# Keys and values of the last cross attention from stored 16-bit halves

**Profile.** How to read it: one execution, slowest core, us unless ns; L and a number is a source line. 1 busy time by engine, 2 the same in 40 slices (tenths; PEclk the granted TensorE clock), 3 DMA queues, 4 the chain that set the end, 5 groups by cost and what they waited for, 6 DMA issues and landing times. The chain is left out here.

```text
span 1940.2 us, 33833 instructions
## 1 busy us (share of the span) xinstructions
PE 1778.8 (92%) x13068; PEld 994.9 (51%) x13068; DVE 1407.3 (73%) x2377; ACT 1061.8 (55%) x1720; POOL 704.2 (36%) x784
## 2 busy tenths in 40 slices
PE   8999999889999999789999899689999999999786
PEld 4787577668888888433333555212222222223354
DVE  1524788757777776777777478888999999995663
ACT  1221555535555555236667333167788888887542
POOL 0554976025555554242331124304141212111442
PEclk9999999989999999878999999679999999999998
DMA  5134888476666664441110457402210101000000
GB/s 192 45 106 145 306 300 291 184 269 254 252 257 253 253 255 165 131 131 26 35 30 15 141 142 217 124 10 70 83 36 18 35 18 36 18 19 1 25 12 33
DMA packets 108563, 239.31 MB, mean 123 GB/s; under 512 B 28666, under 2 KB 79390, under 8 KB 104928
## 3 DMA queue, kind: packets, MB, share of 16 engines
q1 hardware_dynamic: 81444, 198.11, 29.1%
q0 software_dynamic: 24848, 36.95, 7.1%
q10 hardware_dynamic: 2112, 2.10, 0.3%
HBM read 180.77 MB, written 55.74 MB: 122 GB/s over the span
## 5 line engine op out<-in xcount | busy, mean ns | idle before, releaser
L2051 DVE TENSOR_REDUCE Eh_maxima<-Eh_max 128x2 f32<-128x802 f32 x512 | 475.0, 987 | 22.5 <-PE Eh_max L1930 17.7
L2039 ACT ACTIVATE Eh_probs<-Eh_pair 128x1024 f32<-128x1024 f32 (+1 forms) x288 | 287.5, 998 | 117.6 <-PE Eh_pair L1969 117.5
L1411 PE MATMUL C_y<-C_x_high,C_W 128*128 128x256 f16 x1472 | 250.5, 274 | 1.5 <-DVE C_x_low L1651 1.5
L1930 PE MATMUL Eh_max<-Eh_KS,Eh_QS 49*128 49x401 f16 x1024 | 199.4, 359 | 49.5 <-DVE Eh_maxima L2051 39.2
L1992 PE MATMUL Eh_av_ps<-Eh_probs,E_V 128*17 128x512 f32 (+1 forms) x1664 | 223.8, 611 | 0.0
L1411 PE MATMUL C_y<-C_x_low,C_W 128*128 128x256 f16 x736 | 201.6, 274 | 0.0
L2051 DVE TENSOR_REDUCE Dh_maxima<-Dh_max 128x2 f32<-128x1024 f32 x128 | 152.0, 1221 | 44.1 <-PE Dh_max L1938 42.2
L2039 ACT ACTIVATE Eh_probs<-Eh_single 128x512 f32<-128x512 f32 x272 | 161.7, 595 | 29.3 <-PE Eh_single L1969 29.1
L1930 PEld LDWEIGHTS Eh_max<-Eh_KS,Eh_QS 49*128 49x128 f16 x1024 | 50.7, 94 | 238.0 <-DVE Eh_maxima L2051 197.7
L1768 POOL DMA_DIRECT2D Eh_KS<-E_kd x64 | 37.0, 578 | 361.0 <-PE Eh_pair L1969 355.2
L1411 PEld LDWEIGHTS C_y<-C_x_high,C_W 128*128 128x128 f16 x1472 | 144.7, 98 | 19.0 <-issue 1.9
(11 more groups left out here) (417 smaller groups left out, 3644.3 us busy)
## 6 DMA issues: line engine op xcount, KB each, us to landing
C_W<-w_split SPq DMA_DIRECT2D x23, 3072.0 KB, 11.5
w_split<-B_w_parts SPq DMA_DIRECT2D x24, 768.0 KB, 4.5
Eh_KS<-E_kd POOLq DMA_DIRECT2D x64, 150.1 KB, 3.3
C_tail<-in_expert_tail_dram SPq DMA_DIRECT2D x23, 384.0 KB, 8.4
B_places<-in_w_experts_dram SPq DMA_DIRECT2D x10, 768.0 KB, 6.2
A_QT<-in_w_experts_dram SPq DMA_DIRECT2D x8, 768.0 KB, 5.2
w_split<-A_QT SPq DMA_DIRECT2D x8, 768.0 KB, 6.8
early_more<-in_w_experts_dram SPq DMA_DIRECT2D x8, 768.0 KB, 6.7
```

The lines of the kernel that those rows point to most:

```text
L1411: last = mm(y_ps[n % Y_BANKS][:, i, :], W[:, u, a, at_w:at_w + P], x[:, s % 2, k, :], start=(q == 0), stop=(q == len(parts) - 1))
L1930: last = self.nc.tensor.matmul(bank[:, a, 0:self.cw], self.QS[r, slot, p, qt * P:(qt + 1) * P], self.KS[r, slot, p, k0:k0 + self.cw], star ...
L2039: self.nc.scalar.activation(dst, src, ACT.Exp, scale=1.0 / SCORE).then_inc(self.exp_done, 1)
L2051: self.nc.vector.tensor_reduce(self.maxima[:, g % 2, :, p * TPB + qt, c], self.max_ps[n % 2][:, :, 0:self.cw], AX_X, ALU.max).then_inc(sel ...
```

**Old kernel.**

| | us |
|---|---|
| median of 3 runs (1932.51 to 1942.96) | 1937.17 |
| the profiled execution's own time | 1942.36 |
| its span | 1940.2 |
| TensorE busy (92%) | 1778.8 |
| VectorE busy (73%) | 1407.3 |
| ScalarE busy (55%) | 1061.8 |
| GpSimd busy (36%) | 704.2 |

**Reference program.**

```python
# layer 1, cross attention: E = 256, H = 16 heads of 16
q = rope(x @ Wq.T + bq); k = rope(ctx @ Wk.T + bk); v = ctx @ Wv.T + bv
scores = q k.T / sqrt(16), with masked keys left out
out = softmax(scores) @ v @ Wo.T + bo
# layer 0, cross attention: context rows are keys and values
attn = softmax(proj(x) proj(ctx).T / sqrt(256) + fside); out = attn @ ctx
```

**Modification.** The first cross attention stores T_parts of each batch to memory in chunks of keys, two halves together; the last of the four batches is stored after its last N piece is split. A wait keeps T_parts from being overwritten before its store has landed. The last cross attention loads these halves instead of the float32 context, splits wk and wv once into float16 halves (scaled by 64), and makes each key and value product by three float16 matmuls. Scales are taken out in the rotary table and in the copy of the values; the query multiplication by 0.25 * SCALE goes into wq and bq. Each item's halves are stored in two transfers instead of four.

```diff
@@ phase_cross0, sync
+            def store_halves(b):
+                for c in range(S2 // KEY_CHUNK):
+                    c0, w = chunk_at(c)
+                    sp.dma_start(dram["ctx_parts"][b, :, 2 * KD * c0:2 * KD * (c0 + w)].rearrange("p (x w) -> p x w", w=w),
+                                 T_parts[b % 2][:, :, :, c0:c0 + w].rearrange("p a k w -> p (a k) w")).then_inc(halves_stored[b % 2], 16)
...
                     if jobs[j - RING_SLOTS][0] == "W":
                         store(j - RING_SLOTS)
+                    elif jobs[j - RING_SLOTS][0] == "N" and jobs[j - RING_SLOTS][1] >= 1 and jobs[j - RING_SLOTS][2] == 0:
+                        store_halves(jobs[j - RING_SLOTS][1] - 1)
+                    elif jobs[j - RING_SLOTS] == ("N", B - 1, 2):
+                        store_halves(B - 1)
@@ phase_cross0, gpsimd, split
                 if b >= 2:
                     pool.wait_ge(scores_ready if job[0] == "T" else av_ready, (b - 1) * TPB)
+                    if job[0] == "T":
+                        pool.wait_ge(halves_stored[b % 2], 16 * (S2 // KEY_CHUNK) * (b // 2))
@@ phase_cross1, sync
-                    sp.dma_start(ctxT[:, :, c0:c0 + w], dram["ctxT"][b, :, c0:c0 + w].rearrange("(k p) s -> p k s", p=P)).then_inc(ctx_loaded[n % RING], 16)
+                    at = slice(2 * KD * c0, 2 * KD * (c0 + w))
+                    sp.dma_start(halves[:, at], dram["ctx_parts"][b, :, at]).then_inc(ctx_loaded[n % RING], 16)
...
-                    for m in range(2):
-                        both = slice(first.start + m, first.stop, 2)
-                        sp.dma_start(dst[both, u, :, c0:c0 + w].rearrange("g u d s -> (u d) g s"), parts[:, p % 2, m, :, 0:w]).then_inc(stored[p % 2][m], 16)
-                        sp.dma_start(dst[last.start + m, u, :, c0:c0 + w].rearrange("u d s -> (u d) s"), parts[:, p % 2, m, 0, 0:w]).then_inc(stored[p % 2][m], 16)
+                    sp.dma_start(dst[first, u, :, c0:c0 + w].rearrange("g u d s -> (u d) g s"),
+                                 parts[:, p % 2].rearrange("p a m s -> p (a m) s")[:, :, 0:w]).then_inc(stored[p % 2][0], 16)
+                    sp.dma_start(dst[last, u, :, c0:c0 + w].rearrange("m u d s -> (u d) m s"), parts[:, p % 2, 0, :, 0:w]).then_inc(stored[p % 2][1], 16)
@@ phase_cross1, tensor, project (keys) and key (values)
-                            rhs = XT[:, k, b * S:(b + 1) * S] if n is None else ctxT[:, k, c0:c0 + w]
-                            last = mm(pair_ps[p % 2][:, m, 0:w], (wq if n is None else wk)[:, k, m * P:(m + 1) * P], rhs, start=(k == 0), stop=(k == KD - 1))
+                            for i, (x, y) in enumerate(((0, 0), (1, 0), (0, 1))):
+                                last = mm(out, w_parts[:, x, 0, k, cols], chunk(n, y, k, 0, w), start=(k == 0 and i == 0), stop=(k == KD - 1 and i == 2))
...
-                                last = mm(v_ps[i % 2][0:r, q, :], ctxT[:, k, at:at + r], wv[:, k, :], start=(k == 0), stop=(k == KD - 1))
+                                for j, (x, y) in enumerate(((0, 0), (1, 0), (0, 1))):
+                                    last = mm(v_ps[i % 2][0:r, q, :], chunk(n, x, k, at, at + r), w_parts[:, y, 1, k, :],
+                                              start=(k == 0 and j == 0), stop=(k == KD - 1 and j == 2))
@@ phase_cross1, scalar
-                after.scalar(act)
+                for c in range(2):
+                    copy_turned(nc, act, XT, after.turn_ps, c, after.turned, after.copied)
+                for i, place in enumerate((w_parts[:, 0, 0], w_parts[:, 0, 1])):
+                    act.wait_ge(w_scaled, i + 1)
+                    nc.scalar.copy(place.rearrange("p k e -> p (k e)"), staged[:, i, :]).then_inc(w_high, 1)
+                for c in range(2, B):
+                    copy_turned(nc, act, XT, after.turn_ps, c, after.turned, after.copied)
@@ phase_cross1, gpsimd, ahead of after.pool
+                for i, (signal, scale) in enumerate(((wk_loaded, E_WEIGHT), (wv_loaded, E_WEIGHT))):
+                    pool.wait_ge(signal, 16)
+                    nc.gpsimd.tensor_scalar(staged[:, i, :], staged[:, i, :], scale, 0.0, ALU.mult, ALU.add).then_inc(w_scaled, 1)
+                for i, (high, low) in enumerate(((w_parts[:, 0, 0], w_parts[:, 1, 0]), (w_parts[:, 0, 1], w_parts[:, 1, 1]))):
+                    pool.wait_ge(w_high, i + 1)
+                    flat = lambda x: x.rearrange("p k e -> p (k e)")
+                    tt(flat(low), staged[:, i, :], flat(high), ALU.subtract).then_inc(w_low, 1)
@@ phase_cross1, vector
                     if kn is None:
-                        v.tensor_scalar(t[:, n % 2, :, 0:w], t[:, n % 2, :, 0:w], 0.25 * SCALE, None, ALU.mult).then_inc(kept, 1)
+                        dve.sem_inc(kept, 1)
```

More of the change, by code:

```diff
@@ L594, with chunk_at @@
 P_LOG = math.log(4096.0)
+KEY_CHUNK = 3 * P
+E_WEIGHT = 64.0
+E_SCALE = C_SCALE * E_WEIGHT
+E_QUERY = 16.0
+def chunk_at(c):
+    last = S2 // KEY_CHUNK - 1
+    return c * KEY_CHUNK, S2 - last * KEY_CHUNK if c == last else KEY_CHUNK
 class Early:
@@ L829, in phase_cross0 @@
     piece_loaded, w_stored, bias_loaded = sems("piece_loaded", RING_SLOTS), sems("w_stored", PART_SLOTS), sems("bias_loaded", TPB)
-    high, low = sem("high"), sem("low")
+    high, low, halves_stored = sem("high"), sem("low"), sems("halves_stored", 2)
     pool_scaled, pool_high, pool_low, bias_scaled = sem("pool_scaled"), sem("pool_high"), sem("pool_low"), sem("bias_scaled")
@@ L934, in _ @@
                 sp.wait_ge(w_stored[i], 16 * len(range(i, pieces.weights_before(len(jobs)), PART_SLOTS)))
+            for i in range(2):
+                sp.wait_ge(halves_stored[i], 16 * (S2 // KEY_CHUNK) * (B // 2))
         @block.tensor
@@ L2610, in phase_self @@
                             "S V B S T B B V B S R V B B V S S M M"))
-KEY_CHUNK = 3 * P
 QUERY_PLACES = (6, 9, 12, 15)
@@ L2627, in phase_cross1 @@
     KC = S2 // KEY_CHUNK
-    CW = S2 - (KC - 1) * KEY_CHUNK
-    starts = [c * KEY_CHUNK for c in range(KC)]
-    widths = [KEY_CHUNK] * (KC - 1) + [CW]
+    starts, widths = zip(*[chunk_at(c) for c in range(KC)])
+    CW = widths[-1]
     KEYS = B * KC
@@ L2639, in phase_cross1 @@
     places = HeadPlaces(ctx, nc, "Eh", S2, 1, False, qd, kd, mask_rows, (dram["cross_k_rows"], dram["cross_q_rows"]), loaded, 1,
-                        [(row_stored[i], 16 * (KEYS // 2)) for i in range(2)] + [(stored[i][m], 32 * (ITEMS // 2)) for i in range(2) for m in range(2)])
+                        [(row_stored[i], 16 * (KEYS // 2)) for i in range(2)] + [(stored[i][m], 16 * (ITEMS // 2)) for i in range(2) for m in range(2)])
     tiles = [list(range(3 * c, 3 * c + 3)) for c in range(KC)]
@@ L2650, in phase_cross1 @@
         sems = lambda n, k: [sem(f"{n}{i}") for i in range(k)]
-        wq, wk, wv = (sb(n, [P, KD, D]) for n in ("wq", "wk", "wv"))
+        wq, w_parts = sb("wq", [P, KD, D]), sb("w_parts", [P, 2, 2, KD, D], F16)
         bq, bk = (sb(n, [P, 2]) for n in ("bq", "bk"))
@@ L2655, in phase_cross1 @@
         keep = sb("keep", [P, 2, CW], BF16)
-        ctxT = sb("ctxT", [P, KD, S2])
+        halves = sb("halves", [P, 2 * KD * S2], F16)
         mask_row = sb("mask_row", [1, 2, CW], F16)
         t, other = sb("t", [P, 2, 2, S]), sb("other", [P, 2, S])
-        parts = sb("parts", [P, 2, 2, PARTS, S], F16)
+        parts = sb("parts", [P, 2, PARTS, 2, S], F16)
+        staged = t[:].rearrange("p a m s -> p (a m) s")
         pair_ps = [own.enter_context(nc.psum_tensor(f"E_pair{i}", [P, 2, S], F32)) for i in range(2)]
@@ L2664, in phase_cross1 @@
         wk_loaded, wv_loaded, wq_loaded, turn_loaded = sem("wk_loaded"), sem("wv_loaded"), sem("wq_loaded"), sems("turn_loaded", KC)
+        w_scaled, w_high, w_low, bias_scaled = (sem(n) for n in ("w_scaled", "w_high", "w_low", "bias_scaled"))
         ctx_loaded, mask_loaded = sems("ctx_loaded", RING), sems("mask_loaded", RING)
+        bias_loaded = sem("bias_loaded")
         product, rotated, summed, kept, high_ready, low_ready = (sem(n) for n in ("product", "rotated", "summed", "kept", "high_ready", "low_ready"))
@@ L2676, in part_of, with chunk @@
             return b, b * KC + c, starts[c], widths[c]
+        def chunk(n, a, k, first, end):
+            _, _, c0, w = part_of(key_at[n])
+            return halves[:, 2 * KD * c0:2 * KD * (c0 + w)].rearrange("p (a k w) -> p a k w", a=2, w=w)[:, a, k, first:end]
         with nc.Block(no_gpsimd_drain=True) as block:
@@ L2696, in _ @@
                 after.sync(sp)
-                for x, n in ((wk, "wkT"),):
-                    sp.dma_start(x[:], dram[n].rearrange("(k p) e -> p k e", p=P)).then_inc(wk_loaded, 16)
-                sp.dma_start(bk[:], dram["bk"]).then_inc(wk_loaded, 16)
+                for i, n, signal in ((0, "wkT", wk_loaded), (1, "wvT", wv_loaded)):
+                    sp.dma_start(staged[:, i, :].rearrange("p (k e) -> p k e", k=KD), dram[n].rearrange("(k p) e -> p k e", p=P)).then_inc(signal, 16)
```

(48 more changed lines are left out.)

**After the run.** New time over old: 0.9955, so close to no change.

The changed kernel took 1931.15 us (median of 13 runs, 1927.26 to 1942.96), the kernel before in runs beside them 1941.31 us. The ratio is 0.9955, with a 95% interval of 0.9933 to 0.9977: about 9 us, or 0.45%, faster.

A forecast was written before the change was run, and what follows sets the result against it. It took TensorE and VectorE as nearly level in the projection stage, with VectorE pacing it after the change. About 15.5 us off, less allowances for weight splitting, biases and stores, gave about 12 net: 1937.2 to 1925 us, range 1915 to 1937.

The forecast's parts named there:

- The place: The change acts mainly on the stage projecting keys, values and queries of the last cross attention, about 1108 to 1234 us.
- four query multiplications: Projection stage, VectorE: four multiplications of 0.69 us each go, 2.8 us less.
- VectorE's waits for products: Projection stage: VectorE's waits for TensorE's products shrink from 10.7 us in seven waits to about 1.5.
- 144.6 - 15.5 + 1.5: Projection stage: 15.5 us forecast off, against allowances of 1 us for weight splitting and 0.5 us for scaled biases.
- The early wait for the mask row: Projection stage: VectorE's one 2.9 us wait for ScalarE's mask row shrinks by some 2.5 us, as transposes start sooner.
- The issue time behind the last item: End of the projection stage: two store issues fewer behind the last item give back about 1 us.
- splitting the weights: Output projection ahead: scaling and splitting two weight matrices on GpSimd and ScalarE, where ScalarE waits anyway; 1 us allowed.
- the biases: Cost set against the gain: 0.5 us allowed for the scaled biases.
- TensorE's work on keys and values: Projection stage: 13.5 us less on 104 value products, about 13 on 64 key products; 26 in all, mostly off the path.
- VectorE pauses only for products and the mask row: Projection stage: VectorE runs without pause except 10.7 us in seven waits for products and 2.9 us for the mask row.
- The stores of the halves: First cross attention: 4 x 1.64 MB more stored, queuing among prefetched loads; 1 to 2 us allowed.
- The forecast's worst case: Stores hold up loads behind them: 6.6 MB, 33 us if fully exposed, ending near 1958 us; over 0.5% slower had chance 0.08.

**Why the prediction was right, and where it was not.**

The forecast was 12 us less, 1925 us; measured were 0.9955 [0.9933, 0.9977] of the time before, about 9 us less, with a median of 1931.15 us. The forecast gave 0.62 to a gain of over 0.5% and 0.30 to one within 0.5%; 0.45% is the second, and the interval reaches to both sides. The place was right: the stage that projects keys, values and queries went from 144.6 to 135.8 us, 8.8 us less, and no other stretch is seen to change beyond what profiles of the same code scatter.

**The main cause.** TensorE and VectorE were nearly level in this stage (18.50 and 17.02 us busy of 20), and the change takes work off both. Three float16 products replace one in float32 (busy time of the key and value products 94.6 us before, 74.3 after), and VectorE loses four query multiplications of 0.69 us. Either alone does little. With the float16 products alone the stage took 143.5 and 143.0 us: VectorE's waits for products stayed (11.4 us, 11.3 before), as TensorE now waited 13.0 us for ScalarE's copies of values, where it had waited 1.6. With the query multiplication folded into the weights and two store transfers, and nothing else, it took 141.6: VectorE's waits for products grew to 12.6 us. Together they give 8.8 us, more than 1.1 + 3.0. The Trainium skill (FP8 and Floating Point Precision, section Matmul Precision) has true float32 take four passes through the array. Against three float16 products that would be a ratio of 1.33, an estimate from this page; the trace is near it, with 2.75 us for six float32 value products and 2.13 for what replaces them, a ratio of 1.29.

**The step that failed: VectorE's waits for products shrink from 10.7 to about 1.5 us.** They shrank to 6.7 (from 11.3, counted in the same way). The waits for key products went, 4.0 to 0.2 us. Those for query products stayed, 7.2 to 6.5: these products are float32 as before, 3.67 us each, and the forecast took it that TensorE would come to them earlier. It does not, chiefly because of an order of waits, which is read from the program and the timeline; no run changed it. In the last chunk of each batch, with 449 columns, TensorE's last value product waits for ScalarE to copy earlier values out of PSUM. ScalarE makes these copies only after it has rounded the item before, and that waits for VectorE, and at times for the store of the item two back. So TensorE cannot run far ahead of VectorE, and faster products let it wait longer: 7.6 us for these copies, where it was 1.6. Where such a pause was 2.86 us long, the query product behind it also took 5.37 us instead of 3.67, with the granted clock at 0.66 in that window.

**What the waits for stores added.** ScalarE's waits for landing key stores went from 8.3 to 16.7 us. With a third place for each item's float16 halves, so that ScalarE need not wait for the store, the changed kernel's stage took 131.3 us and no query product was slow; the same third place in the kernel before gave 144.0, against 144.6, so the wait cost next to nothing there. Of the 4.5 us (4 against the second profile) 1.3 are VectorE's waits for products, which were still 5.4 us: the forecast's 1.5 was not reached there either. Some 2.5 are VectorE's own instructions, busy for 109.0 us of the stage instead of 111.6 and 111.3, chiefly as the making of one key mask, 2.32 us there and at most 0.39 here, no longer ran into a late subtraction on GpSimd. The forecast had no term for that. So it is by luck that 131.3 is close to its own 144.6 - 15.5 + 1.5 = 130.6. The gain from the third place is shown in the profile; in the timed runs it is within their scatter.

**Point by point.** The early wait for the mask row, 2.9 us, vanished (2.5 were forecast). The four query multiplications went, 2.8 us, but VectorE's busy time in the stage fell by only 1.6 us (113.2 to 111.6), for the reason just given. The issue time behind the last item fell by 1.0 us, as forecast (5.59 to 4.61 from VectorE's last multiplication to the heads). The first rotation came 0.4 to 0.9 us later in the stage in eight profiles with the new products, where 1 us was allowed for splitting the weights and 0.5 for the biases. TensorE's work on keys and values fell by 20.3 us, not 26. The forecast had set 0.458 us for a float32 value product, a sixth of a group of six up to the end of its last, against 0.32 to 0.33 us for three float16 ones, counted from start to start. Counted alike, a sixth of a group went from 0.458 to 0.355 us. One key product also ran at the lower clock, 4.13 us instead of 2.45. This was off the path, as the forecast said. Its statement that VectorE pauses only for products and the mask row left out a wait of 2.2 us for GpSimd's low half, which stayed (2.1).

**The stores of the halves** in the first cross attention were allowed 1 to 2 us and cost nothing measurable: the stretch took 183.8 us on average in seven profiles, and 183.7 to 184.7 without them. The reason that the forecast gave, that they queue among prefetched loads, is only half of it: the DMA engines had just enough time left, 0.87 busy before and 0.98 after in the same window. With every store made twice the stretch took 216.5 us and the program 1958.81. The forecast's worst case, 33 us for 6.6 MB fully exposed, was thus near the price of a second set (30.6 us more in the stretch). That the allowance for the first set was not needed is luck, and it hides a part of the miss: in the stage the terms came to 14.0 us, 5.2 more than the 8.8 measured, while the whole was forecast at 12 and came to about 9.

**What stays open.** Why the whole exceeds the sum of its parts by 4.7 us is shown only in part: with the products alone, two query products ran slow instead of one, and VectorE waited 2.6 us instead of 0.2 in an early chunk. With three places the products alone were worth 4.3 us. Why the clock falls behind one pause and not behind another is not shown. Whether copying the values ahead of the rounding would free the rest was not tried.

**What to carry to other kernels.**

When two engines are level in a stage, cut both or expect little: one alone gave 1.1 or 3.0 us here, both 8.8. Before counting a wait as gone with the instruction that ends it, follow what that instruction itself waits for: here ScalarE, which works in its program's order, tied TensorE's products to VectorE's progress, and TensorE waited 7.6 us where it had waited 1.6. Look for the engine that a late store delays in the end: a third buffer took another 4.5 us off the stage's profile, the larger part from VectorE's own instructions and not from the wait that it removed. The added stores cost nothing while the DMA engines had time left (0.87 busy, then 0.98), and as much again cost 30.6 us, so read their busy share in that stage before adding one, and don't price it by doubling it.

**What the hardware showed.**

A short pause of TensorE can cost twice: 2.86 us idle and then 1.70 us more on the next query product (5.37 against 3.67 us, granted clock 0.66), at the same item in two profiles of the changed kernel. It need not: with the products alone and a third place, a pause of 2.85 us at that item was followed by a product of 3.67 us at a clock of 1.00, and one of 2.32 us at the fourth query item by one of 5.37. In the 5 us up to the query product TensorE had been busy for 1.84 us in the changed kernel, and for 1.84 and 2.37 in these two.

The making of the key mask on VectorE (L2907), 0.36 us as a rule, took 2.32 us once in each of the two profiles of the changed kernel, and ended 0.3 us after a subtraction on GpSimd that had begun before it:

```profile
1192.00 2.67 POOL L2879 TENSOR_TENSOR E_parts<-E_t,E_parts 128x1024 f16<-128x1024 f32 x1 [5.15 <-ACT E_parts L2840]
...
1192.60 2.32 DVE L2907 TENSOR_SCALAR E_keep<-E_mask 128x449 bf16<-128x449 int32 x1
```

With four store transfers, and in both profiles of the products alone, the multiplication by the key mask, 0.96 us as a rule, took 2.76 to 2.77 us and ended 0.8 us after the same subtraction. None of the profiles with a third place, with float32 products or of the kernel before has such a record of either. The Trainium skill (SBUF — State Buffer, section SBUF: two separate sides) has VectorE and GpSimd share one pair of ports, held for the whole instruction by whichever starts first; on VectorE's side this concerns instructions in a two-port mode or with two inputs in SBUF. The trace agrees for the multiplication, which has two inputs in SBUF and ended about its own length after GpSimd, and for the making of the mask as far as its end goes, 1194.92 us against 1194.67; that the latter runs in a two-port mode no run here shows.
